# An adaLN attention and mixture-of-experts layer on one core: in the first program part, which engine makes the third bf16 parts of the q outputs

## The edit

The subtraction that makes the third part (`part_3`) of o = 0 and o = 1 moves from VectorE's list to GpSimd's. A second pair of semaphores (`part3_p`) counts those; SyncE's stores of q and VectorE's `rest_1` for o below 2 wait on it in place of `part3`. GpSimd now does, for each block, `part_3(0)` and `part_3(1)` of this block and then the two low parts of the next; the first block's low parts stand ahead of the loop and the last block's third parts behind it. `part_3(2)` and `part_3(3)` stay on VectorE, in their places. In the setup two semaphores are merged into others, with the same waits.

```diff
+POOL_THIRDS = 2
...
+        part3_p = sems("part3p_")
...
                     for o in range(4):
                         to = (q_parts, k_parts)[o // 2]
-                        wait_apart(sp, part3[p], FIRST + 4 * i + o + 1, passed)
+                        if o < POOL_THIRDS:
+                            wait_apart(sp, part3_p[p], FIRST + POOL_THIRDS * i + o + 1, passed)
+                        else:
+                            wait_apart(sp, part3[p], FIRST + (4 - POOL_THIRDS) * i + o - POOL_THIRDS + 1, passed)
                         sp.dma_start(to[P * (o % 2):P * (o % 2 + 1), :, cols],
                                      parts[p][:, o, :, :]).then_inc(stored[p], 16)
...
-                with pool.Fori(0, NBLK // 2) as i:
+                def low_parts(p, i):
+                    for k in range(KK):
+                        pool.wait_ge(ht_high[p], FIRST + KK * i + k + 1)
+                        nc.gpsimd.tensor_tensor(ht_lo[p][:, k, :], ht[p][:, k, :], ht_hi[p][:, k, :].bitcast(F32),
+                                                ALU.subtract).then_inc(ht_low[p], 1)
+
+                def part_3(p, i):
+                    for o in range(POOL_THIRDS):
+                        pool.wait_ge(part2[p], FIRST + 4 * i + o + 1)
+                        nc.gpsimd.tensor_tensor(parts[p][:, o, 2, :], rest[:, o, :], parts[p][:, o, 1, :], ALU.subtract
+                                                ).then_inc(part3_p[p], 1)
+
+                low_parts(0, 0)
+                last = NBLK // 2 - 1
+                with pool.Fori(0, last) as i:
                     for p in range(2):
-                        for k in range(KK):
-                            pool.wait_ge(ht_high[p], FIRST + KK * i + k + 1)
-                            nc.gpsimd.tensor_tensor(ht_lo[p][:, k, :], ht[p][:, k, :],
-                                                    ht_hi[p][:, k, :].bitcast(F32), ALU.subtract
-                                                    ).then_inc(ht_low[p], 1)
+                        part_3(p, i)
+                        low_parts(*following(p, i))
+                part_3(0, last)
+                low_parts(1, last)
+                part_3(1, last)
...
                 def rest_1(p, i, o):
                     dve.wait_ge(part1[p], FIRST + 4 * i + o + 1)
-                    dve.wait_ge(part3[1 - p], FIRST + 4 * (i + p))
+                    if o < POOL_THIRDS:
+                        dve.wait_ge(part3_p[1 - p], FIRST + POOL_THIRDS * (i + p))
+                    else:
+                        dve.wait_ge(part3[1 - p], FIRST + (4 - POOL_THIRDS) * (i + p))
...
                 def part_3(p, i, o):
+                    if o < POOL_THIRDS:
+                        return
                     dve.wait_ge(part2[p], FIRST + 4 * i + o + 1)
```

More of the change, by code:

```diff
@@ L287, in block1 @@
         setup_in = sem("setup_in")
-        id_zero, id_done = sem("id_zero"), sem("id_done")
+        id_done = sem("id_done")
         c_steps, c_exp = sem("c_steps"), sem("c_exp")
-        mod_mm, gate_mm = sem("mod_mm"), sem("gate_mm")
+        mod_mm = sem("mod_mm")
         gate_steps = sem("gate_steps")
@@ L332, in _ @@
             def _(pool):
-                nc.gpsimd.memset(ident[:, :], 0.0).then_inc(id_zero, 1)
-                pool.wait_ge(id_zero, 1)
+                nc.gpsimd.memset(ident[:, :], 0.0).then_inc(id_done, 1)
+                pool.wait_ge(id_done, 1)
                 nc.gpsimd.affine_select(out=ident[:, :], in_=ident[:, :], compare_op=ALU.not_equal, fill=1.0,
@@ L432, in gate_guard @@
                 def gate_guard():
-                    dve.wait_ge(gate_mm, 1)
+                    dve.wait_ge(mod_mm, 1)
                     g = bank(0, B).rearrange("p (b n) -> p b n", b=B)
@@ L446, in gate_guard @@
                                                    ).then_inc(gate_steps, 1)
-                    dve.wait_ge(mod_mm, 1)
+                    dve.wait_ge(mod_mm, 2)
                     m = bank(4)[:, 0:4 * KK * B].rearrange("p (w k b) -> p w k b", w=4, k=KK)
@@ L524, in _ @@
                 pe.wait_ge(setup_in, 48)
-                pe.wait_ge(id_done, 1)
+                pe.wait_ge(id_done, 2)
                 pe.wait_ge(c_steps, 4)
@@ L532, in _ @@
                                                   wmod_s[:, k, off:off + D], start=(k == 0), stop=(k == KK - 1))
-                mm.then_inc(gate_mm, 1)
+                mm.then_inc(mod_mm, 1)
                 for w, which in enumerate((0, 1, 3, 4)):
```

## The program it belongs to

```python
mod = (_silu(L0_c) @ L0_wmod).reshape(L0_c.shape[0], 6, 1, -1)
sa, ca, ga, sb, cb, gb = (mod[:, 0], ..., mod[:, 5])
h = _layernorm(x, axis=-1) * (1 + ca) + sa
qkv = jnp.einsum('bsm,qhdm->qbhsd', h, W_qkv)   # inside the attention
Q, K, V = (qkv[0], qkv[1], qkv[2])
```

## Where the time went without the edit

| | us |
|---|---|
| median of 3 runs (lowest, highest) | 2840.85 (2838.92, 2843.6) |
| the profiled execution, its own time | 2842.23 |
| its span, first to last instruction | 2840.5 |
| `block1` within the span, to its last values store issued | 0 to 216.2 |

### Its profile

The page is one execution under the profiler, slowest core; times in us unless marked ns, Lnnn a source line. Parts: engine busy times, 40 slices in busy tenths (PEclk is TensorE's granted clock), DMA queues, the critical chain, the costliest instruction groups (busy, mean ns, idle before and its releaser), DMA issues. The chain is left out here.

```text
span 2840.5 us, 49399 instructions
## 1 busy us (share of the span) xinstructions
PE 2546.2 (90%) x16192; PEld 1300.7 (46%) x16192; DVE 2196.9 (77%) x5304; ACT 1732.0 (61%) x3557; POOL 656.7 (23%) x683
## 2 busy tenths in 40 slices
PE   5896899999999999999999999999986669999990
PEld 5771233333333333333333333333322569999990
DVE  6996998888888888888888888788821857777761
ACT  3660167777766666666666666666675247777760
POOL 1224332200001101011010110101011336555563
PEclk8995699999999999999999999999998679999995
DMA  3879778702304033140331404224022635555548
GB/s 135 292 278 270 284 274 284 231 15 73 87 17 118 29 95 96 32 119 28 96 89 38 119 28 96 57 70 103 17 51 85 192 91 92 91 91 91 83 77 251
DMA packets 217599, 331.29 MB, mean 117 GB/s; under 512 B 27024, under 2 KB 157584, under 8 KB 217360
## 3 DMA queue, kind: packets, MB, share of 16 engines
q1 hardware_dynamic: 137728, 170.68, 20.9%
q0 software_dynamic: 58512, 136.67, 19.0%
q10 hardware_dynamic: 21120, 20.97, 2.3%
HBM read 140.23 MB, written 187.20 MB: 115 GB/s over the span
## 5 line engine op out<-in xcount | busy, mean ns | idle before, releaser
L986 ACT ACTIVATE probs<-ps 128x512 f32<-128x512 f32 (+3 forms) x2560 | 1195.5, 538 | 691.9 <-PE ps L1266 359.3
L1010 DVE TENSOR_REDUCE early<-ps 128x1 f32<-128x512 f32 x1536 | 1001.6, 684 | 109.3 <-PE ps L1192 103.4
L1192 PE MATMUL ps<-kh,qs 96*128 96x512 bf16 (+3 forms) x2560 | 893.3, 365 | 89.8 <-DVE early L1010 30.1
L1266 PE MATMUL ps<-qs,kh 99*128 99x512 bf16 (+3 forms) x2560 | 834.8, 352 | 20.5 <-ACT probs L986 16.5
L1282 PE MATMUL ps<-probs,vs 128*32 128x512 f32 (+3 forms) x5120 | 605.0, 545 | 0.0
L1192 PEld LDWEIGHTS ps<-kh,qs 96*128 96x128 bf16 x2560 | 250.0, 99 | 712.8 <-DVE early L1010 317.9
L1006 DVE CUSTOM_DVE_ANT_0 junk<-ps,causal 128x128 bf16<-128x128 f32 (+3 forms) x1024 | 480.0, 483 | 63.4 <-PE ps L1192 58.7
L1266 PEld LDWEIGHTS ps<-qs,kh 99*128 99x128 bf16 x2560 | 247.7, 98 | 300.6 <-ACT probs L986 188.8
L1681 POOL DMA_INDIRECT acc<-y,to x156 | 251.6, 1613 | 117.3 <-ACT y L1736 70.8
L921 POOL DMA_INDIRECT rows_out<-row,place_a x96 | 95.4, 994 | 728.7 <-DVE place_a L700 684.9
L1270 PE MATMUL ps<-ident_b,causal_b 128*128 128x128 bf16 x1024 | 214.3, 220 | 0.0
(11 more groups left out here) (227 smaller groups left out, 2918.8 us busy)
## 6 DMA issues: line engine op xcount, KB each, us to landing
rows_out<-row POOLq DMA_DIRECT2D x129, 544.0 KB, 3.6
xg<-rows_out SPq DMA_DIRECT2D x39, 544.0 KB, 3.8
v_ones<-vt SPq DMA_DIRECT2D x16, 1024.0 KB, 6.3
vs<-v_ones SPq DMA_DIRECT2D x16, 1024.0 KB, 10.7
contexts<-ctx_out SPq DMA_DIRECT2D x64, 256.0 KB
q_parts<-parts SPq DMA_DIRECT2D x32, 384.0 KB, 3.8
k_parts<-parts SPq DMA_DIRECT2D x32, 384.0 KB, 4.6
qs<-q_parts SPq DMA_DIRECT2D x64, 192.0 KB, 6.9
```

The costliest lines, as they stand in the source:

```text
L986: nc.scalar.activation(probs[u % PB][:, h, q0:TB], bank(s % SB)[:, q0:TB], ACT.Exp, scale=SCALE).then_inc(exp_done, 1)
L1010: nc.vector.tensor_reduce(early[:, h, t, k0 // CW:k0 // CW + 1], tile, AX.X, ALU.max).then_inc(max_done, 1)
L1192: nc.tensor.matmul(tile[:, 0:w], qh[a % HR][0:STACK, t * P:(t + 1) * P], kh[a % HR][0:STACK, k0:k0 + w], start=True, stop=True).then_inc(m ...
L1266: mm = nc.tensor.matmul(bank(s % SB)[:, q0:TB], kh[a % HR][:, kt * P:(kt + 1) * P], qh[a % HR][:, j * TB + q0:(j + 1) * TB], start=True, s ...
```

## Timing with the edit

Change in run time: -0.39%.

| | before | after |
|---|---|---|
| median of 20 runs, us | 2840.85 | 2832.24 |
| lowest and highest | 2832.57, 2855.63 | 2821.22, 2844.87 |
| span of the profiled execution | 2840.5 | 2829.4 |
| last values' store issued, us from the span's start | 216.2 | 200.9 |

The ratio of after to before is 0.9961 with a 95% interval of 0.9948 to 0.9975: 11.1 us less, between 7.1 and 14.8. The medians differ by 8.6. The change makes the kernel faster, by 0.39%, and the time lies inside the stated range, near the forecast of 2828.4.

What follows compares the result with a forecast made beforehand. VectorE, partly waiting on GpSimd, was taken to bound the first part's steps. Steps falling from 11.01 to 10.12 us give 14 x 0.89 = 12.5 us, so 2828.4 us against the median of 2840.85; range 2824 to 2843.

Steps and rivals of the forecast that it cites:

- The bound: First program part: VectorE bounds the steps, busy 136.08 of 143.09 us, in a loop of 11.00 us over several engines.
- the lock: Some VectorE instructions cannot proceed while GpSimd subtracts; one gets through between two back-to-back GpSimd instructions.
- Where GpSimd's instructions fall: In each step, third parts start at N+3.79 and N+5.17; low parts follow at once and end at N+8.98, 0.76 later.
- N: Moment in a step when the normalised rows are ready; the next was forecast 10.12 us later in place of 11.01.
- The price s: GpSimd's start-to-start time for one third part, 512 columns with a bf16 operand; taken as 1.255 us from the float32 row.
- the working's own formula, 8.86 + s: Step length in us with s as the third part's start-to-start time, valid up to s = 1.38.
- What VectorE does meanwhile: Small addition waits to N+6.43, first normalising instruction to N+8.98, next N at 10.12; half of the 1.77 us returns as waiting.
- The last two steps, the queues, the setup: Last two steps counted at nothing, within 0.7 us; stores behind q's not held; merged setup semaphores cost nothing.
- What follows starts behind a barrier and shifts as a whole: Everything behind the first part moves earlier by the part's whole gain, 12.5 us.
- The lock repays it all: Rival: further VectorE waits on GpSimd leave a gain of 3.9 or 1.5 us, 2837 or 2839.4; chance 0.12.
- The slow rival: GpSimd slow on bf16: with s above 1.77 us it bounds the step; at 2.51, 21 us more, 2862; chance 0.11.
- TensorE as the bound: Rival: the lock spares the normalising instructions, TensorE's 9.64 us per step is the floor, 19 us gained, 2821.7; chance 0.06.

Runs made afterwards that it cites:

- Output 0 alone: Only the third part of output 0 goes to GpSimd, that of output 1 stays on VectorE; against the kernel before, ratio 0.9995, steps mostly 11.00 us.
- output 1 alone: Only the third part of output 1 goes to GpSimd, that of output 0 stays on VectorE; against the kernel before, ratio 0.9988, steps of 10.69 us.
- the version with both edits: Changed kernel without VectorE's small addition, GpSimd's third part of output 1 behind the low parts, `rest` wait mended; ratio 0.9953, steps of 9.74 us in the mean.
- the kernel with the doubled third part: Changed kernel, but GpSimd makes the third part of output 1 twice, first into a spare tile; ratio 0.9997, steps of 10.77 us.

## Looking back

### Why the prediction was right or wrong

*The bound.* Right. VectorE's steps were held by the lock and by the order around it. Output 0 alone shows it most plainly: 0.59 us of VectorE's work fewer and the same 11.00.

*Where GpSimd's instructions fall.* Right to 0.05 us up to the third parts. With N at 103.41 - 9.93 = 93.48, the two third parts start at N+3.76 and N+5.12 (forecast 3.79 and 5.17), the low parts end at N+8.80 (8.98).

*The price s.* This is the step that was mis-sized: "I take 1.255". It is 1.12 from start to start, so the bf16 subtraction is shorter than the float32 one and not equal to it; the lower bound, 1.13 from L1910, was the nearer row. With 1.12 the working's own formula, 8.86 + s, gives 9.98 against the measured 9.93 of the step shown. The fourteen steps take 139.35 us (49.83 to 189.18) where they took 154.16, 14.8 us less in place of 12.5, and the part ended 15.3 sooner.

*What VectorE does meanwhile.* Right: the small addition ends with the second of four instructions, the reciprocal is not held, the first normalising instruction is, and N follows GpSimd's end by 1.13 (forecast 1.14). The groups above show the rest: L490 is lengthened by its waits (0.527 in the mean), and L514 has its plain 0.68 but for two beside the last low parts (0.89 and 1.78).

*The last two steps, the queues, the setup.* Counted at nothing: 15.3 against the 14.8 of the fourteen steps leaves 0.5 us for them all, no more than the part's end moves between executions.

*"What follows starts behind a barrier and shifts as a whole".* It shifts, but from one execution to the next it is longer or shorter by up to 21 us for its own reasons, more than the gain. That the forecast of 2828.4 is near the median of 2832.24 is in part luck, as two deviations offset each other: a part 2.8 us shorter than forecast, and a first measurement whose gain is some 4 us (by the ratio) to 7 us (by the medians) smaller than the part's.

*The rivals.* "The lock repays it all" is what happens with output 0 alone, where the return is 0.59 of 0.59, and with output 1 alone some 0.9 of 1.18; with both moved, 1.08 of 1.77 us stay. The Trainium skill, Perfetto Trace Analysis, section "Optimizing Scalar/DVE Operations", warns that moving work between these two engines might not help. The runs show both: 11.00 us for one half of the change and 9.93 for the whole. The slow rival had s above 1.77; it is 1.12. TensorE as the bound (9.64 by its busy time) was not reached by the change; the version with both edits came to 9.49 in some steps, so the busy time had put that floor some 0.15 too high, and met the stores in the others.

*The lock itself.* The small addition takes 0.98 or 0.99 in the steps shown in which it misses a boundary, in place of 0.17 to 0.38, while L507 and the reciprocal do not wait: at most 0.69 and 0.18. The Trainium skill, SBUF — State Buffer, section "Who interferes with whom", has it so: the shared port pair goes whole to whoever starts first, and a VectorE instruction with at most one SBUF input outside the two-port modes does not take it. The trace agrees for L507, which reads PSUM and one SBUF operand and keeps 0.684 in the mean beside GpSimd's work, and for the third part with its two SBUF operands, 1.26 in place of 0.68 with output 0 alone. L490, with one large SBUF operand, waits too (0.91 in place of 0.40 for the first of a step); by that rule it would have to run in a two-port mode, which no run here shows.

### What to carry to other kernels

When two engines share a port, follow the loop in time and ask which instruction of one waits for which of the other; a share of busy time says neither what a removed instruction is worth (0.59 us removed, 0.0 gained in most steps) nor that a half-idle engine has room (1.12 us added, 0.84 lost per step). Moves that do nothing alone can be worth 1.08 us together, so try the pair before dropping either half. A late store makes those behind it in its queue late too (the values', 6 us after they were ready). And read a gain of 15 us in the part where it is made, by its own steps and its end, when the rest of the program scatters by 20.

### What the runs showed of the hardware that was not expected

GpSimd's subtraction with a bf16 operand and a bf16 result took 1.17 us for 512 columns where the one with float32 operands took 1.30, in every profile; from start to start 1.12 against 1.25.

The scatter behind the first part goes with the granted clock: the profiles with 10 to 14 us at the lower level in the attention have 2610 to 2614 us from fill to end, those with 31 to 38 us 2617 to 2625, the one with 61 us 2631, and the profiles that are not in the table fit in (20 to 38 us, 2613 to 2625). TensorE was busy 85% or more of the 40 us ahead of each such spell of 3 to 10 us, and how many came differed between executions of the same kernel, some at much the same place (829 and 827 us in two profiles of the kernel after, none there in the third). What sets them no run here shows, and that they cause the scatter is argued from this order alone.

Between two back-to-back GpSimd instructions exactly one waiting VectorE instruction got through, in the setup before, in the small addition and, in the kernel with the doubled third part, in the middle of normalise (2.70 us for the four, 10.77 for the step, as worked out from that rule). Where the one that got through was a whole third part, with output 0 alone, GpSimd's second low part took 1.73 in place of 1.30.
